# A spectral-filter prologue rebuilt: channel sums taken from the spectra, blur applied by frequency

## What was changed

The sync engine issues x first, in eight pairs of batches, then the tables, then all of layer 1's weights. The spectra are taken of x alone, a pair of batches in one matmul for each parity; their eviction subtracts the spectrum of q as a bias and sums over the channels in the same instruction. The last four batches' sums come from a reduction over x on VectorE instead. The blur becomes a factor for each frequency (`turns`), with a correction for the padded edges (`edge_rows`, `rhs`), so that diagonals, blur matmuls and the transposes of w go. VectorE builds the odd half of the first Fw. The mask's columns, the folding into w_min (six instructions) and the squares of the source (four) move to VectorE inside the loop, the source's rstd to GpSimd inside the loop. The tables of the host change with it.

```diff
...
             def _(sp):
-                for to, from_ in first_tables:
-                    sp.dma_start(to, from_).then_inc(tables_in, 16)
                 for i, end in enumerate(X_ENDS):
                     start = X_ENDS[i - 1] if i else 0
                     sp.dma_start(XT[:, start:end], d["xT"][:, start:end]).then_inc(x_in[i], 16)
-                    if i == 1:
-                        sp.dma_start(Wt, tiles(d["t_W"])).then_inc(wt_in, 16)
+                sp.dma_start(sel, d["t_sel"]).then_inc(sel_in, 16)
                 for to, from_ in late_tables:
                     sp.dma_start(to, from_).then_inc(late_in, 16)
-
-            @block.gpsimd
...
                 for loads, done in ((layer_early, early_in), (layer_src, src_in), (layer_bias, bias_in),
                                     (layer_srcT, srcT_in), (layer1, weights_in)):
                     for to, from_ in loads:
-                        pool.dma_start(to, from_).then_inc(done, 16)
+                        sp.dma_start(to, from_).then_inc(done, 16)
...
+                for n in range(EARLY_PAIRS, PAIRS):
+                    pool.wait_ge(x_in[x_group(2 * n + 1)], 16)
+                    for par, op in enumerate((ALU.add, ALU.subtract)):
+                        h_ = nc.gpsimd.tensor_tensor(D[:, 2 * n:2 * n + 2, par, :], XT[:, 2 * n:2 * n + 2, 0, :],
+                                                     XT[:, 2 * n:2 * n + 2, 1, :], op)
+                    h_.then_inc(late_half_ok, 1)
...
+                    if n == 0:
+                        nc.gpsimd.tensor_tensor(
+                            Fw[:, 0, 0], Fh[:, 0].unsqueeze(1).broadcast_to([P, GK, P]),
+                            wT[:, 0, k0:k0 + GK, b].unsqueeze(2).broadcast_to([P, GK, P]),
+                            ALU.mult).then_inc(Fw_ok, 1)
+                        return
...
-                def channel_sums(b):
-
...
+                for to, from_ in head_tables:
+                    act.dma_start(to, from_).then_inc(head_in, 16)
+                for to, from_ in width_tables:
+                    act.dma_start(to, from_).then_inc(width_in, 16)
 
                 def spectrum_out(n):
-                    act.wait_ge(D_ps, n + 1)
-                    nc.scalar.activation(D[:, 2 * n:2 * n + 2].rearrange("p b t c -> p (b t c)"),
...
+                    act.wait_ge(D_ps, 2 * n + 1)
+                    for par in range(NT):
+                        act.wait_ge(D_ps, 2 * n + par + 1)
+                        for b in (2 * n, 2 * n + 1):
+                            a = nc.scalar.activation(D[:, b, par, :], spectrum_bank(n, par)[:, b % 2 * C:(b % 2 + 1) * C],
+                                                     ACT.Identity, bias=bias_q[:, par, b:b + 1],
+                                                     accum_out=sumD[:, par, b:b + 1])
+                    a.then_inc(D_sb, 1)
...
+                act.wait_ge(*ready("Q"))
+                spectrum_out(0)
+                act.wait_ge(z_ok, 1)
+                nc.scalar.activation(pdf, pdf, ACT.Exp, scale=-0.5).then_inc(pdf_ok, 1)
+                for n in range(1, EARLY_PAIRS):
                     spectrum_out(n)
-                act.wait_ge(src_in, 16 * OWN)
-                act.wait_ge(csum_ok, NT * SUMS_ON_SCALAR)
...
+                nc.scalar.activation(unused[:, 1:2], one[:], ACT.Sqrt)
+                act.wait_ge(*ready("prod"))
+                nc.scalar.activation(root, root, ACT.Sqrt).then_inc(root_ok, 1)
+                nc.scalar.activation(unused[:, 2:3], one[:], ACT.Exp)
+                act.wait_ge(*ready("arg"))
+                nc.scalar.activation(e, e, ACT.Exp, scale=-0.1).then_inc(th_ok, 1)
+                spectrum_out(EARLY_PAIRS)
...
                 def spectrum(n):
 
-                    pe.wait_ge(half_ok, 2 * n + 2)
+                    late = n >= EARLY_PAIRS
+                    pe.wait_ge(late_half_ok if late else half_ok, n + 1 - (EARLY_PAIRS if late else 0))
                     if n >= 2:
                         pe.wait_ge(D_sb, n - 1)
-                    for j in range(2):
-                        for par in range(NT):
...
+                    for par in range(NT):
+                        nc.tensor.matmul(spectrum_bank(n, par).rearrange("p (b c) -> p b c", b=2),
+                                         FTh[:, par * P:(par + 1) * P], D[:, 2 * n:2 * n + 2, par, :],
+                                         start=True, stop=True).then_inc(D_ps, 1)
...
+                for n in range(4, EARLY_PAIRS):
                     spectrum(n)
...
+                pe.wait_ge(*ready("S"))
+                nc.tensor.matmul(data, edge_sel[:, 0], S[:, 0, :], start=True, stop=False)
+                pe.wait_ge(*ready("S_all"))
+                for par in range(NT):
+                    nc.tensor.matmul(data[0:EDGE0], mean_sel[:, par], S_all[:, par:par + 1].broadcast_to([P, B]),
+                                     start=False, stop=False)
+                nc.tensor.matmul(data, edge_sel[:, 1], S[:, 1, :], start=False, stop=True).then_inc(made_ps, 1)
+                for par in range(NT):
+                    m = nc.tensor.matmul(head_bank[:, par * B:(par + 1) * B], pairs[:, par], S[:, par, :],
+                                         start=True, stop=True)
+                m.then_inc(made_ps, 1)
+                pe.wait_ge(*ready("rhs"))
+                pe.wait_ge(*ready("edge"))
+                for par in range(NT):
+                    m = nc.tensor.matmul(ps[6][:, par * P:(par + 1) * P], edge_rows[:, par * P:(par + 1) * P], rhs,
+                                         start=True, stop=True)
+                m.then_inc(made_ps, 1)
+                nc.tensor.matmul(ps[2][:, 0:P], all_columns(small[:, ROW_TAP:ROW_TAP + 1]), rhs,
+                                 start=True, stop=True).then_inc(made_ps, 1)
...
+                pe.wait_ge(*ready("ZZ"))
+                for par in range(NT):
+                    m = nc.tensor.matmul(ps[7][:, par * P:(par + 1) * P], pairs[:, par], ZZ[:, par * P:(par + 1) * P],
+                                         start=True, stop=True)
+                m.then_inc(made_ps, 1)
+                for par in range(NT):
+                    nc.tensor.matmul(ps[6][:, 0:P], all_columns(small[:, ROW_SIGN + par:ROW_SIGN + par + 1]),
+                                     ZZ[:, par * P:(par + 1) * P], start=(par == 0), stop=(par == 1))
+                nc.tensor.matmul(ps[6][:, P:P + 1], Fh[:, 0, :], S_all[:, 0:1], start=True, stop=False)
+                nc.tensor.matmul(ps[6][:, P:P + 1], Fh[:, 1, :], S_neg, start=False, stop=True).then_inc(made_ps, 1)
+                for n in range(EARLY_PAIRS, PAIRS):
+                    pe.wait_ge(*ready("u"))
                     spectrum(n)
...
                 def inverse(n):
 
                     b, _ = group(n)
-                    pe.wait_ge(Fw_ok, n + 1)
                     if n == 0:
-                        pe.wait_ge(D_sb, SPECTRA)
-                        pe.wait_ge(wT_sb, 2)
-                        pe.wait_ge(film_th, 3)
-                    if n:
+                        pe.wait_ge(*ready("Fw0"))
+                    else:
+                        pe.wait_ge(Fw_ok, n + 1)
                         pe.wait_ge(od_ok, n)
                     for k in range(GK):
...
+                def sum_and_difference(n):
+
+                    dve.wait_ge(x_in[x_group(2 * n + 1)], 16)
+                    for par, op in enumerate((ALU.add, ALU.subtract)):
+                        v = nc.vector.tensor_tensor(D[:, 2 * n:2 * n + 2, par, :], XT[:, 2 * n:2 * n + 2, 0, :],
+                                                    XT[:, 2 * n:2 * n + 2, 1, :], op)
+                    v.then_inc(half_ok, 1)
...
+                full = [P, NT, KN, B]
+                dve.wait_ge(D_sb, EARLY_PAIRS)
+                nc.vector.scalar_tensor_tensor(out=S[:, :, 0:E_], in0=Q[:, :, 0:E_], scalar=float(C),
+                                               in1=sumD[:, :, 0:E_], op0=ALU.mult, op1=ALU.add)
+                dve.wait_ge(*product("late"))
+                nc.vector.tensor_copy(S[:, :, E_:B], head_bank[:, 144:144 + NT * LATE].rearrange("p (t b) -> p t b", t=NT)
+                                      ).then_inc(done_dve, 1)
+                dve.wait_ge(*ready("S"))
+                nc.vector.tensor_reduce(S_all, S, AX.X, ALU.add).then_inc(done_dve, 1)
+                nc.vector.tensor_tensor(by_kernel(U), turns[:, 0:NT].unsqueeze(3).broadcast_to(full),
+                                        S.unsqueeze(2).broadcast_to(full), ALU.mult)
+                dve.wait_ge(*ready("S_all"))
+                nc.vector.tensor_scalar(S_neg, S_all[:, 1:2], -1.0, None, ALU.mult)
+                dve.wait_ge(row_mask_ok, 1)
+                dve.wait_ge(*product("data"))
+                nc.vector.tensor_tensor(rhs.rearrange("p (k b) -> p k b", k=KN),
+                                        side_bank[:, L:L + B].unsqueeze(1).broadcast_to([P, KN, B]),
```

(197 more changed lines are left out.)

410 lines of the change are left out of this document (176 added, 234 removed).

## The computation

```python
s = jnp.pad(x.sum(axis=1), ((0, 0), (K // 2, K // 2)), mode='edge')       # K = 15
for i in range(KNUM):                                                      # 8
    g = _gaussian_kernel1d(sigmas[i, 0], center_shift[i, 0])
    blur = conv_general_dilated(s[:, None, :], g[None, None, :], (1,), 'VALID')[:, 0, :]
    vfft = jnp.fft.fft(jnp.broadcast_to(blur[:, None, :], (B, C, L)), axis=-1)
    mx = jnp.mean(vfft)
    my = jnp.mean(qfft)
    cov = (vfft - mx) * (qfft - my)
    a = jnp.sum((vfft - mx) ** 2, axis=2, keepdims=True)
    b = jnp.sum((qfft - mx) ** 2, axis=2, keepdims=True)
    w = 1.0 - jnp.exp(-jnp.abs(cov / (a * b + 0.001)) * 0.1)
    vfilt = qfft * (1.0 - w) + xfft * w
    outs.append(jnp.abs(jnp.fft.ifft(vfilt, axis=-1)) + x)
# then batch normalization over all outs, attention over the 8 outs, and layer 1
```

## The kernel as it stood

| | |
|---|---|
| median of 3 runs | 442.31 us (441.42 to 442.7) |
| profiled execution, slowest core | span 440.6 us (cores 434.7 to 440.6) |
| busy: TensorE, VectorE, ScalarE, GpSimd | 367.3, 315.6, 281.9, 183.8 us |
| prologue | 0 to 53 us |
| filter loop | 53 to about 205 us |
| moved by DMA | 15.64 MB, nearly all in the first 55 us |

### One profiled run, no edit

The page is one execution under the profiler, slowest core; times in us unless marked ns, Lnnn a source line. Parts: engine busy times, 40 slices in busy tenths (PEclk is TensorE's granted clock), DMA queues, the critical chain, the costliest instruction groups (busy, mean ns, idle before and its releaser), DMA issues.

```text
span 440.6 us, 6246 instructions; the slowest of 8 cores (434.7 to 440.6 us)
## 1 busy us (share of the span) xinstructions
PE 367.3 (83%) x2248; PEld 293.4 (67%) x2248; DVE 315.6 (72%) x637; ACT 281.9 (64%) x533; POOL 183.8 (42%) x142
## 2 busy tenths in 40 slices
PE   1689788787888878889999869878987888889997
PEld 0579577665666656677889646556755666668885
DVE  5559189999999999998884685965776475424443
ACT  3733469999999999998454623654653664542332
POOL 0099469999999999974200020400005000000100
PEclk9969899999999999999895897999998899999999
DMA  7979900000000000000400000000000000000000
GB/s 176 312 223 293 216 15 0 0 0 2 1 0 1 0 0 1 1 1 1 107 1 0 2 1 0 1 3 0 2 1 0 1 0 1 1 1 2 23 2 24
DMA packets 6242, 15.64 MB, mean 36 GB/s; under 512 B 1700, under 2 KB 3268, under 8 KB 5572
## 3 DMA queue, kind: packets, MB, share of 16 engines
q0 software_dynamic: 2080, 8.27, 7.2%
q1 hardware_dynamic: 3556, 6.84, 5.2%
q10 hardware_dynamic: 576, 0.14, 0.2%
HBM read 14.85 MB, written 0.52 MB: 35 GB/s over the span
## 4 chain that ended last, share of the span: by engine, by line
PE 35%; DVE 10%; ACT 3%; issue 2%; DVEq 0%; ACTq 0%
PE bank L1576 6%; PE bank L179 5%; DVE mx L1936 4%; PE bank L1454 4%; PE bank L1507 3%; PE bank L1589 3%; PE bank L1468 3%; PE bank L1425 2%; PE bank L1616 2%; PE bank L1560 2%; DVE oT L1925 1%; PE bank L1411 1%; PE bank L1493 1%; PE bank L1495 1%; DVE MB L1943 1%
## 5 line engine op out<-in xcount | busy, mean ns | idle before, releaser
L615 PE MATMUL bank<-D,Fw 128*128 128x256 f32 x256 | 63.6, 391 | 25.1 <-POOL Fw L385 23.9
L615 PEld LDWEIGHTS bank<-D,Fw 128*128 128x128 f32 x256 | 46.2, 189 | 42.2 <-POOL Fw L385 35.6
L397 POOL TENSOR_TENSOR y<-y,o 128x1024 f32<-128x1024 f32 x28 | 66.5, 2373 | 10.3 <-ACT y L491 9.3
L385 POOL TENSOR_TENSOR Fw<-Fh,wT 128x1024 f32<-128x1024 f32 x32 | 61.3, 1915 | 8.4 <-PE bank L621 6.5
L621 PE MATMUL bank<-D,Fw 128*128 128x256 f32 x256 | 60.5, 379 | 0.0
L1121 POOL TENSOR_TENSOR rstd<-mse,mhalf 128x2 f32<-128x2 f32 x6 | 4.3, 719 | 133.9 <-DVE mse L2016 68.0
L621 PEld LDWEIGHTS bank<-D,Fw 128*128 128x128 f32 x256 | 48.6, 190 | 6.6
L1936 DVE TENSOR_REDUCE mx<-bank 128x2 f32<-128x512 f32 x64 | 41.1, 685 | 16.6 <-PE bank L1468 16.0
L808 DVE SCALAR_TENSOR_TENSOR y<-bank,q_half,od 128x1024 f32<-128x1024 f32 x32 | 40.9, 1278 | 16.7 <-PE bank L621 10.5
L1260 ACT ACTIVATE o<-bank 128x512 f32<-128x512 f32 x64 | 37.3, 594 | 24.2 <-PE bank L1495 22.0
L811 DVE SCALAR_TENSOR_TENSOR bank<-bank,q_half,od 128x1024 f32<-128x1024 f32 x32 | 41.0, 1283 | 0.0
(11 more groups left out here) (314 smaller groups left out, 770.7 us busy)
## 6 DMA issues: line engine op xcount, KB each, us to landing
o<-in_xT SPq DMA_DIRECT2D x3, 1024.0 KB, 12.9
w_gu<-in_gu_wT POOLq DMA_DIRECT2D x1, 2048.0 KB, 19.1
o<-in_xT SPq DMA_DIRECT2D x2, 512.0 KB, 6.6
w_down<-in_down_wT POOLq DMA_DIRECT2D x1, 1024.0 KB, 21.1
w_min<-in_mha_in_wT POOLq DMA_DIRECT2D x1, 768.0 KB, 4.8
w_qkv<-in_qkv_wT POOLq DMA_DIRECT2D x1, 768.0 KB, 9.2
y<-in_film_wT SPq DMA_DIRECT2D x1, 512.0 KB, 13.2
src<-in_fside POOLq DMA_DIRECT2D x2, 256.0 KB, 5.2
```

Of the source, the lines that this page charges most:

```text
L385: nc.gpsimd.tensor_tensor(Fw[:, n % 2], Fh[:].unsqueeze(2).broadcast_to([P, NT, GK, P]), wT[:, :, k0:k0 + GK, b].unsqueeze(3).broadcast_to ...
L397: nc.gpsimd.tensor_tensor(o_place(n, 1).rearrange("p (k c) -> p k c", k=GK), y[:, n % 3, 1, :].rearrange("p (k c) -> p k c", k=GK), XT[:, ...
L615: m = nc.tensor.matmul(odd_bank[:, k * C:(k + 1) * C], Fw[:, n % 2, 1, k, :], D[:, b, 1, :], start=True, stop=True)
```

## A guess before measuring

The prediction took a serial stretch ahead of a filter loop with nearly full engines as what the change shortens: 442.3 - 14.5 (earlier first filtered matmul) + 3 (added loop work) = 431 us, range 425 to 438.

## Measured

The edit cost 1.1% of the run time.

The changed kernel takes 447.59 us (median of 4 runs) against 442.5 us for the kernel before: ratio 1.0111, 95% interval 1.0083 to 1.0138. It is slower by 1.1%, where 431 us, 2.6% faster, was forecast.

The account below looks back on a forecast made before the run.

Parts of the forecast that it names:

- charged 3 us: Filter loop: six foldings and four sums of squares on VectorE, about 430 ns each, 4.3 us, partly hidden; 3 us added.
- the start of the loop: First filtered matmul, at 53.1 us before, was to start near 38.5 us, 14.5 us earlier.
- the pace: Prologue: ScalarE's spectra evictions, six pairs of four at about 590 ns, 14.2 us, from 10.5 to 25.5 us.
- The chain of small operations with its handovers: Behind the spectra: some 22 VectorE operations, 7 us, plus 4 to 5 us of handovers; wT near 37 us.
- from wT to the first filtered matmul: End of the prologue: wT near 37 us, first filtered matmul near 38.5 us, last spectra multiplied inside the chain.
- The rival named in the prediction: Prologue chain takes 24 us instead of 12, loop starts at 50 us, added loop work makes 443 us; slower: chance 0.03.

## Review

### Why the prediction was wrong

**The main cause of the slower time is work moved into a full loop.** From first to last filtered matmul the loop took 142.0 us before and 146.8 us after, on nearly every core. With the six foldings, the squares and the rstd put ahead of the loop again, on engines that stood idle there, it took 142.6 us, and the kernel 441.8 us instead of 446.2 us (the medians here leave out outliers like the changed kernel's 469.7 us), level with the kernel before. The prediction saw the cost and charged 3 us; the loop grew by 4.8 us. It took the operations at 430 ns from a VectorE row of the prologue; four foldings of one kind took 1202 ns on average (346 to 2136), and foldings and squares together 9.1 us instead of 4.3. GpSimd works 45 of 50 us in that loop. Two foldings with hardly any GpSimd instruction beside them took 340 ns each; one begun 0.4 us into a GpSimd instruction of 2.36 us took 2136 ns and ended 0.15 us behind it. The Trainium skill, "SBUF — State Buffer", section "Who interferes with whom", lists `tensor_scalar` among the VectorE operations that can contend with GpSimd for a port pair, which it calls "an exclusive lock". By that rule a folding waits for GpSimd's instruction of 1.9 or 2.4 us; the 346 to 2136 ns agree. That the moved work lengthens the loop is shown by the run; that the lock makes the foldings long is read from durations.

**The step that failed furthest is the start of the loop.** Forecast was 14.5 us earlier, on the ground that evicting the spectra on ScalarE would be the pace, 14.2 us from 10.5 to 25.5 us. Measured was 0.6 us earlier on the mean core and 3.0 us later on the slowest. The pace was not ScalarE's: two evictions back to back begin 0.45 us apart, since the reading of the sum overlaps the next one, so 24 of them are 10.8 us of work, not 14.2 (the forecast added 403 and 187 ns). On the slowest core the first began at 16.9 us and the last early one ended at 42.1 us, and ScalarE waited 21.0 us for TensorE, 11.2 us of them for the first spectrum. Three things, none of them in the sum, stood behind the waits:

- Late tables. The change issues x first, and the small tables beside it on another queue. The identity landed at 12.0 us and the centers at 19.1 us, against 5.2 and 4.4 us before for the last tables waited for. TensorE, working in order, stood before the taps' products until 22.9 us with a spectrum ready behind them. With the tables issued ahead of x the first filtered matmul came 4.4 us earlier (51.9 to 47.5 us, mean of the cores), and the kernel took 442.4 us. Even then the first eviction began at 15.3 us on the slowest core, not at 10.5 us, as x itself landed at 11.4 us.
- GpSimd's sums beside VectorE's. On five cores two sums of VectorE took 5.2 us instead of 1.28 us. With the tables ahead and GpSimd's sums held back until VectorE's were made, the start came another 3.6 us earlier (43.9 us), 439.4 us in all. The same section of the Trainium skill, "SBUF — State Buffer", has `tensor_tensor` with both inputs in SBUF contend with GpSimd's reads; the timelines agree.
- TensorE's clock. In the kernel before TensorE was busy at a granted 1.00 from 31 to 44 us, with the 60 blur matmuls, which the change removes, in that work. After the change it stood idle from 21 to 23 us, dropped to 0.50 at 23.3 us and stayed there to 40.4 us on the slowest core, and in the chain it fell again. With 25 matmuls added whose results nobody reads, it stayed at 1.00 from 24 to 41 us and the last core's start moved from 56.1 to 50.6 us (mean 51.9 to 49.6 us), but the kernel took 446.4 us, no less than without them. The Trainium skill, "TensorE: Matmul & The Clock Gate", section "Part 1: The HAM clock gate", says that the low clock is the default and activity releases it; the rise under added matmuls agrees. The two cores with that long low stretch are the two whose loop began last (56.1 and 55.3 us against 48.5 to 51.7 us), and the later of them sets the time.

**What held, in part by luck.** The chain of small operations with its handovers was put at 11.5 us; it took 12.0 us (42.17 to 54.18 us on the slowest core, 10.1 to 12.4 us over the cores), and 1.9 instead of 1.5 us passed from wT to the first filtered matmul. But it ran at a mean granted clock of 0.57 there, which the forecast did not have; on cores that kept 1.00 through it, in the runs with added matmuls, it took 9.7 to 10.0 us. The rival named in the prediction came close: a start at 50 us and 443 us, with a mean start of 51.9 us and 447.6 us measured. It was given the wrong ground, a chain twice as long; it was the spectra that took longer, and 3% was too small a chance for it.

**What adds up.** With the moved work out of the loop, the tables ahead of x, GpSimd's sums held back and 20 matmuls added, the start is at 41.1 and 41.6 us on the two cores (of six read) whose clock stayed at 1.00 through the chain: 11 of the forecast 14.5 us. On these two the early evictions ran from 13.8 and 14.3 us to 29.9 and 30.4 us, against 10.5 to 25.5 us forecast, the chain took 10.0 us instead of 11.5 and the way behind it 1.1 instead of 1.5 us. So the missing 3 us lie in the spectra, which the 20 matmuls may in part have held up. On the other four the clock fell and the start was at 45.3 us; the kernel took 435.2 us.

### What to carry to other kernels

A sum over the busy times of a new prologue does not give its length: look at every engine's order for what it stands behind, at when the small tables land if a large load goes first, and at how far apart an engine's instructions start, which can be less than their durations add up to. Work moved "beside" a loop whose engines are 95% busy is not free, and a VectorE duration taken where GpSimd rests does not hold where it works. Where dense matmuls are removed, price those that remain at TensorE's lower clock.

### What the runs showed of the hardware

A TensorE that is busy all the time can stay at the low clock: from 24 to 41 us of the changed kernel it was busy 17.00 of 17 us at 0.52 on the slowest core. And the granted clock says 1.00 before its first change although the pace is the low one. Weight loads of back-to-back passes, ahead of the change and in a stretch at 0.50 (timeline of the slowest core after the change):
```profile
15.66 0.34 PEld L662 LDWEIGHTS bank<-D,FTh 128*128 128x128 f32 x1 [0.52 <-issue]
...
16.52 0.34 PEld L662 LDWEIGHTS bank<-D,FTh 128*128 128x128 f32 x1 [0.52 <-issue]
...
35.47 0.34 PEld L662 LDWEIGHTS bank<-D,FTh 128*128 128x128 f32 x1 [0.52 <-issue]
...
36.32 0.34 PEld L662 LDWEIGHTS bank<-D,FTh 128*128 128x128 f32 x1 [0.52 <-issue]
```
They are 0.86 and 0.85 us apart, though the windows give 1.00 at 15 to 20 us and 0.50 at 35 to 40 us.

VectorE did not take turns with GpSimd either: with the tables ahead of x, its pair of sums began at 23.52 us, waited out GpSimd's four back-to-back instructions (22.48 to 27.40 us) and ended at 28.56 us, one of the two taking 4.44 us. A table of 64 KB issued at 1.66 us beside 4 MB of x landed at 12.0 us; issued at 1.18 us on the queue of x and ahead of it, it was used at 3.2 us.
